# Cross-attention: value products of two key tiles in one run, uneven dealing of the products for the maxima

**Trace summary.** How to read it: one execution, slowest core, us unless ns; L and a number is a source line. 1 busy time by engine, 2 the same in 40 slices (tenths; PEclk the granted TensorE clock), 3 DMA queues, 4 the chain that set the end, 5 groups by cost and what they waited for, 6 DMA issues and landing times. The chain is left out here.

```text
span 1406.4 us, 24468 instructions
## 1 busy us (share of the span) xinstructions
PE 1231.0 (88%) x7660; PEld 778.1 (55%) x7660; DVE 956.7 (68%) x1904; ACT 653.3 (46%) x1553; POOL 436.2 (31%) x526
## 2 busy tenths in 40 slices
PE   7889899898897598989799879999897699999996
PEld 3445455455455473456445654466343588888884
DVE  6765774774782487868675968767782567767776
ACT  2541450550460275668366846666565233333331
POOL 4444443452551370025100620044000034343432
PEclk9899899899898699999899999999998699999999
DMA  8000000000000001000100010000000333233320
GB/s 308 16 1 0 15 0 0 15 0 0 0 0 24 20 2 48 2 2 2 49 1 2 2 49 2 1 1 1 1 2 0 107 103 125 105 105 109 121 98 30
DMA packets 19531, 51.65 MB, mean 37 GB/s; under 512 B 3629, under 2 KB 7597, under 8 KB 19311
## 3 DMA queue, kind: packets, MB, share of 16 engines
q1 hardware_dynamic: 15965, 39.49, 8.2%
q10 hardware_dynamic: 3474, 11.00, 2.1%
HBM read 49.16 MB, written 1.32 MB: 36 GB/s over the span
## 5 line engine op out<-in xcount | busy, mean ns | idle before, releaser
L1422 ACT ACTIVATE probs<-xscore 128x512 f32<-128x512 f32 (+1 forms) x416 | 225.2, 593 | 117.9 <-PE xscore L895 115.9
L1145 DVE TENSOR_REDUCE mx_part<-wide 128x1 f32<-128x448 f32 x352 | 198.1, 619 | 22.2 <-PE wide L862 21.3
L1609 PE MATMUL gate_up<-h_parts,w_parts 128*128 128x512 f32 x792 | 195.8, 397 | 3.8 <-DVE w_parts L1659 3.8
L1609 PEld LDWEIGHTS gate_up<-h_parts,w_parts 128*128 128x128 f32 x792 | 151.6, 192 | 38.3 <-issue 4.2
L1766 POOL TENSOR_TENSOR act_w<-prod,mix_w 128x512 f32<-128x512 f32 x66 | 107.3, 1626 | 191.9 <-DVE prod L1718 162.8
L895 PE MATMUL xscore<-qTx,kTx 128*128 128x256 bf16 (+1 forms) x832 | 138.0, 283 | 23.8 <-DVE qTx L1170 13.5
L915 PE MATMUL outs<-probs,v 128*32 128x256 f32 (+2 forms) x1792 | 144.4, 397 | 0.1
L521 ACT ACTIVATE probs<-score,negm 128x128 f32<-128x128 f32 (+1 forms) x256 | 103.7, 427 | 61.8 <-DVE negm L388 61.8
L472 POOL TENSOR_TENSOR probs<-probs,rden 128x512 f32<-128x512 f32 x64 | 92.5, 1466 | 127.8 <-DVE rden L402 127.8
L895 PEld LDWEIGHTS xscore<-qTx,kTx 128*128 128x128 bf16 (+1 forms) x832 | 63.7, 100 | 121.9 <-ACT probs L1422 81.5
L1802 ACT ACTIVATE th<-gate_up 128x512 f32<-128x512 f32 x66 | 39.5, 598 | 173.7 <-PE gate_up L1609 173.7
(11 more groups left out here) (179 smaller groups left out, 2030.6 us busy)
## 6 DMA issues: line engine op xcount, KB each, us to landing
mix_w<-mix_rows SPq DMA_DIRECT2D x33, 512.0 KB, 3.9
weights<-in_pairs SPq DMA_DIRECT2D x33, 384.0 KB, 4.1
ctxT<-in_ctxT SPq DMA_DIRECT2D x3, 1601.0 KB, 6.8
w_qkv<-in_qkv_wT ACTq DMA_DIRECT2D x3, 1024.0 KB, 9.9
w_out<-in_out_wT ACTq DMA_DIRECT2D x1, 2048.0 KB, 20.3
ctxT<-in_ctxT ACTq DMA_DIRECT2D x1, 1601.0 KB, 21.9
b_qkv<-in_qkv_b ACTq DMA_DIRECT2D x3, 512.0 KB, 10.9
xT<-in_xT SPq DMA_DIRECT2D x4, 256.0 KB, 2.8
```

The source lines that it names most:

```text
L1145: nc.vector.tensor_reduce(mx_part[:, q, e, c - 1:c] if c else mx[:, q, e, 0:1], max_bank(g, i)[:, 0:cols], AX_X, ALU.max).then_inc(mx_read ...
L1422: nc.scalar.activation(probs[0:n, m % 6, :, :].rearrange("p e t -> p (e t)"), score[pair][0:n, :], ACT.Exp).then_inc(exp_done, 1)
L1609: mm = nc.tensor.matmul(gate_up[:, c, s, :], w_parts[:, slot, w, lo:lo + P], h_parts[:, h, k, c * HALF:(c + 1) * HALF], start=(i == 0), st ...
```

**Starting point.**

- median of 3 executions: 1402.22 us (1402.14 to 1406.92)
- the profiled execution: time, span: 1408.18 us, 1406.4 us
- granted TensorE clock, mean: 0.944
- busy TensorE / VectorE / ScalarE / GpSimd: 88% / 68% / 46% / 31%
- line 915, value products: x1792, 144.4 us busy, 0.1 us idle before
- line 895, scores: x832, 138.0 us busy, 23.8 us idle before
- line 862, products for the maxima: x448, 107.6 us busy, 2.3 us idle before
- line 1422, exponentials (ScalarE): x416, 225.2 us busy, 117.9 us idle before
- line 1145, maxima of 448 columns (VectorE): x352, 198.1 us busy, mean 619 ns

**Reference program.**

```
q = rms_norm(x @ w_q.T + b_q, g_q).reshape(b, -1, HEADS, HEAD_DIM)
k = rms_norm(ctx_txt @ w_k.T + b_k, g_k).reshape(b, -1, HEADS, HEAD_DIM)
v = (ctx_txt @ w_v.T + b_v).reshape(b, -1, HEADS, HEAD_DIM)
...
s = jnp.einsum('bqhd,bkhd->bhqk', q, k) * SCALE
if kv_mask is not None:
    s = jnp.where(kv_mask[:, None, None, :], s, jnp.float32(-1000000000.0))
p = jax.nn.softmax(s, axis=-1)
return jnp.einsum('bhqk,bkhd->bqhd', p, v)
...
out = (txt_x + img_x).reshape(b, -1, DIM)
return out @ w_o.T + b_o
```

**Modification.** The value products of an even tile are left out of its step and done in the next one, ahead of those of the odd tile; tile 12, which is alone, is done in its own step. This holds for all four groups of a batch. The products for the maxima of a group, before 2, 3, 3, 3, 3, 2, 3, 3, 3, 3 in the steps 0 to 9, become 3, 2, 4, 2, 3, 2, 4, 2, 4, 2. Number, shape and operands of all products are as before.

```diff
     SPAN = 10
+    DONE_BY = [LEAD + (N_CH - LEAD) * min(3 * (u // 2) + 2 * (u % 2), 3 * SPAN // 2) // (3 * SPAN // 2) for u in range(K_TILES + 1)]
...
+            def weigh_pair(b, g, t):
+
+                if t % 2 or t == K_TILES - 1:
+                    for u in range(t - t % 2, t + 1):
+                        weigh_values(b, g, u)
+
...
                         if t + 1 < K_TILES:
                             scores(b, g, t + 1)
-                        for i in range(*(LEAD + (N_CH - LEAD) * min(u, SPAN) // SPAN for u in (t, t + 1))):
+                        for i in range(DONE_BY[t], DONE_BY[t + 1]):
                             max_chunk(b, g + 1, i)
-                        weigh_values(b, g, t)
+                        weigh_pair(b, g, t)
                         if t == 3 and g:
                             turn_outputs(b, g - 1)
...
                     if step < K_TILES:
-                        weigh_values(b, g, step)
+                        weigh_pair(b, g, step)
```

**Outcome.** Change in run time: +1.1%.

The kernel became slower: 1418.41 us (1415.55 to 1420.26) against 1402.18 us, a ratio of 1.011 with a 95% interval of 1.0078 to 1.0141. The profiled execution has a span of 1418.5 us at a mean granted clock of 0.940; that of before had 1406.4 us at 0.944.

What follows compares the result with a forecast made beforehand. TensorE was taken to set the pace of steady steps, with pairs then held by the wait for exponentials. 18 us in twelve groups, 3 us in the last and zero in joined groups were summed as 22: 1424 us, between 1406 and 1432.

Steps and rivals of the forecast that it cites:

- 18 us for twelve groups: Twelve groups with products for the maxima: each loses 1.5 us, 18 us in all.
- the wait for the exponentials: Score banks: second half of next scores starts 1.64 us after the scores before; TensorE stands idle in even steps.
- Two sets of value products together: Value products of a pair: running two sets together saves nothing, 1.14 us, twice 0.57.
- pairs of steps with six products for the maxima: Steady steps, first three groups: a pair takes 3.47 us instead of 3.36; three such pairs lose 0.11 each.
- those with five: Steady steps, first three groups: a pair takes 3.47 us instead of 3.17; two such pairs lose 0.30 each.
- steps 10 and 11: End of a group, no products for the maxima: lose about 0.55 us, a whole set that filled the wait.
- The last group of the last batch: The last batch's fourth group: loses 0.55 us six times, 3 us.
- The three groups joined with key projections: Joined groups: put at zero, since they save switches and have other waits.
- one way to a gain: Switches cost 0.35 us a pair, not 0.1, and joined groups gain too: near 1392 us; chance of faster 0.10.

**Why the prediction was right, and which of its steps were wrong.**

**The cause.** The change makes the kernel 1% slower (1418.4 us against 1402.2, and 1418.9 against 1405.6 in a second set) because the moved value products used to fill a wait. A score bank is rewritten only when ScalarE has taken its exponentials, and the second half of the next scores therefore starts no earlier than about 1.64 us after the scores before them (1.56 in the last batch). In a step without value products TensorE gets there early, stands idle, and does the value products afterwards: the two steps of a group that have no products for the maxima took 2.98 us instead of 2.55. The runs show it. The pairing of the value products without the new dealing of the products for the maxima took 1422.5 us, and the dealing without the pairing 1404.2 us against 1405.2, so the pairing is the cause. With exponentials of half the columns (0.33 us each instead of 0.56) a group of steady steps lost 0.18 us by the change instead of 0.74, and the whole kernel nothing: 1390.1 us with it, 1394.9 without. And with pairs kept only where products for the maxima stand between the scores the kernel took 1407.2 us against 1405.6. On top of the wait comes a part, 4 to 7 us, that goes with a lower granted clock; its cause stays open.

**The sum.** The forecast was 1424 us, 22 us more; 13 to 16 us were measured. (Its terms, 18 us for twelve groups and 3 us for the last one, add up to 21.) Its direction and its mechanism, the wait for the exponentials, held, and three of its terms were wrong. That the time came within 6 us of the forecast is in part luck: the wait cost less than half of what was forecast, and a lower clock that the forecast did not have made up for some of it.

*Two sets of value products together were put at 1.14 us, twice 0.57; they take 1.01.* The figure came from tile 2, whose two sets have one row and 128 rows. There the loading of weights stands idle for 0.41 us between the sets, as it also does between a set and the scores or transposes behind it. Two sets of 128 rows have no such gap: the first costs 0.43 us, and only the one followed by another kind of product costs 0.57. The Trainium skill, TensorEngine Tiling (Array Packing), section Key Properties, says that a change of tiling mode drains TensorE. The traces fit that, though they show only the time it costs: about 0.10 us on the way into the value products, 0.14 us on the way out, and about as much between sets of one and of 128 rows. So pairs of steps with six products for the maxima lost nothing (3.36 us before and after, forecast 3.47), those with five lost 0.15 to 0.18 us instead of 0.30, and steps 10 and 11, which have none, lost 0.43 instead of 0.55. A group lost 0.74 to 0.76 us in the first three batches and 0.56 in the last, where the forecast had 1.5: about 8 us in twelve groups instead of 18. This is read from the second and third group of each batch. The first group begins with waits of other engines and partly at the lower clock, so that its time from mark to mark varied by several us already before; it is taken to lose the same.

*The last group of the last batch, without products for the maxima, was put at 3 us; it lost 2.2* (19.92 to 22.14 us).

*The three groups joined with key projections were put at zero.* Without a fall of the granted clock in it, a joined group with pairs took 78.45 us, in the run of the pairing alone, against 78.87 before: 0.4 us less. But in the two traces of the whole change all six joined groups have a stretch at the lower clock, and the first three took 79.99 to 81.49 us. Against 78.45 each, the falls cost 7.4 us in one trace of the change and 6.0 in the other; the one fall in the trace before cost 1.5. TensorE waits there for VectorE and GpSimd, and the value products that used to run between these waits have moved on: in the first group it is busy for 1.33 of 4 us instead of 1.66, and the next 4 us have a granted clock of 0.61, that is mostly 1.2 instead of 2.4 GHz. The Trainium skill, TensorE: Matmul & The Clock Gate, section What's actually happening, says that the throttled rate is the default and that activity releases it; the order seen here, first a stretch with little work and then the lower clock, agrees.

Put together, the twelve groups, the last one and the three joined groups without the clock give 8.3 + 2.2 - 1.3 = 9.2 us, and a line through the executions of all kernels, time against mean granted clock, puts the change 9 us above the kernel before at equal clock. The other 4 to 7 us go with the lower clock (0.943 against 0.948 on average; one thousandth is worth 1.1 us in these executions). Why the clock fell in all six joined groups of the change was not settled. With the pairing alone, where their code is the same and TensorE is busy for 1.32 of the same 4 us, it fell in only one of three. With the shorter exponentials it fell in two of three without the change and in none with it. So neither the pairing nor the emptier stretch alone decides it; where the waits fall in time may.

**What the forecast left out.** The forecast named one way to a gain, that switches between kinds of products cost 0.35 us a pair instead of the 0.1 it counted. The traces give 0.24 us, more than was counted. But VectorE needs 0.555 us for each maximum of 448 columns, 3.33 us for the six of a pair, and TensorE's two steps already took 3.36. With shorter exponentials TensorE waited for VectorE instead, and the pair stayed at 3.34 us. So the change had next to nothing to win in the pairs with six products for the maxima, even without the wait that it opened.

**What to carry to other kernels.**

Before work of the same engine is moved together, ask what it covers where it stands: a product that runs while another engine empties a buffer is nearly free there, and costs most of its length behind the wait (here 0.43 of 0.57 us). Count the saving only up to the pace of the next engine; here TensorE (3.36 us) and VectorE (3.33) were within 0.03 us of each other in a pair of steps. When a cost is read from two like instructions in a row, see that they have the same shape.

**What the runs showed of the hardware.**

Sets of four float32 value products side by side (128 rows, 32 columns each, 256 moved) follow each other every 0.43 us, but 0.57 us pass when products of another shape follow, even if only the number of rows changes. In the first group joined with key projections, 4 us with TensorE busy for 1.33 of them were followed by 4 us at a granted clock of 0.61 after the change. With the pairing alone TensorE was busy for 1.32 us of the same stretch, and the clock stayed at 1.00; before the change it was busy for 1.66 us, at 1.00 as well.
